# FFN products interleaved chunk by chunk, and a row-wise scratch for V, in a transformer layer on eight cores

**Profiler page.** How to read it: one execution, slowest core, us unless ns; L and a number is a source line. 1 busy time by engine, 2 the same in 40 slices (tenths; PEclk the granted TensorE clock), 3 DMA queues, 4 the chain that set the end, 5 groups by cost and what they waited for, 6 DMA issues and landing times.

```text
span 3686.8 us, 45287 instructions; the slowest of 8 cores (3673.9 to 3686.8 us)
## 1 busy us (share of the span) xinstructions
PE 2930.7 (79%) x14338; PEld 1301.9 (35%) x14338; DVE 2464.1 (67%) x4170; ACT 1393.8 (38%) x1794; POOL 314.3 (9%) x878
## 2 busy tenths in 40 slices
PE   0866647676666782999999999999999999999997
PEld 0332223233332340334434433433433433443443
DVE  1444444445554644788888788788788778888876
ACT  0565536666666450322322222222232232232232
POOL 1000000000000000111111111111111111111110
PEclk9978878888788896999999999999999999999999
DMA  9588875887777426344344344344334334434422
GB/s 152 103 170 160 169 135 125 132 155 142 151 132 138 76 47 191 59 83 81 66 84 86 61 86 83 64 82 83 70 77 83 75 72 83 80 67 83 86 58 61
DMA packets 864877, 367.64 MB, mean 100 GB/s; under 512 B 806464, under 2 KB 820800, under 8 KB 863232
## 3 DMA queue, kind: packets, MB, share of 16 engines
q1 hardware_dynamic: 829552, 280.57, 42.1%
q10 hardware_dynamic: 27648, 75.51, 7.7%
q0 software_dynamic: 7440, 8.66, 1.7%
HBM read 196.88 MB, written 75.50 MB: 74 GB/s over the span
## 4 chain that ended last, share of the span: by engine, by line
PE 39%; DVE 26%; issue 11%; DMA 11%; ACT 6%; SPq 5%; POOL 1%; DVEq 1%; ACTq 0%; POOLq 0%
PE pF L475 15%; PE pH L463 13%; PE pj L368 6%; DMA tT<-tn 4%; DVE hb L796 4%; PE pY L449 4%; DMA vscr<-vn 4%; DVE gm L801 4%; ACT gi L595 3%; SPq L198 2%; DVE gq L816 2%; SPq L191 1%; DVE pT L663 1%; PE pj L383 1%; DVE bnz L767 1%
## 5 line engine op out<-in xcount | busy, mean ns | idle before, releaser
L463 PE MATMUL pH<-w,uT 128*128 128x512 fp8e4 x4096 | 939.7, 380 | 178.0 <-DVE hb L796 161.2
L475 PE MATMUL pF<-w,gT 128*128 128x512 fp8e4 x4096 | 896.7, 380 | 5.7 <-DMA gT<-gi 5.7
L590 ACT ACTIVATE hb<-hb 128x512 f32<-128x512 f32 x512 | 321.5, 628 | 1439.1 <-DVE hb L796 1439.1
L368 PE MATMUL pj<-tT,wq 128*128 128x512 bf16 x2048 | 515.5, 412 | 163.3 <-DMA tT<-tn 92.7
L463 PEld LDWEIGHTS pH<-w,uT 128*128 128x128 bf16 x4096 | 384.2, 98 | 723.4 <-issue 301.1
L475 PEld LDWEIGHTS pF<-w,gT 128*128 128x128 bf16 x4096 | 401.2, 98 | 490.9 <-issue 9.2
L796 DVE SCALAR_TENSOR_TENSOR hb<-pH,k,b1b 128x512 f32<-128x512 f32 x512 | 378.4, 739 | 6.9 <-PE pH L463 6.6
L368 PEld LDWEIGHTS pj<-tT,wq 128*128 128x128 bf16 x2048 | 201.7, 104 | 461.9 <-issue 292.8
L801 DVE TENSOR_REDUCE gm<-hb 128x1 f32<-128x512 f32 x512 | 347.4, 678 | 15.0 <-ACT hb L590 15.0
L408 PE MATMUL pO<-pT,vh 128*64 128x128 bf16 x1024 | 59.6, 283 | 284.4 <-DVE oT L673 159.8
L383 PE MATMUL pj<-wq,tT 128*128 128x512 bf16 x1024 | 261.7, 414 | 16.4 <-DVE vn L639 9.6
(11 more groups left out here) (89 smaller groups left out, 2579.8 us busy)
## 6 DMA issues: line engine op xcount, KB each, us to landing
xs<-x SPq DMA_DIRECT2D x128, 256.0 KB
wst<-w1T ACTq DMA_DIRECT2D x64, 512.0 KB
wst<-w2T ACTq DMA_DIRECT2D x64, 512.0 KB
xb<-x SPq DMA_DIRECT2D x128, 256.0 KB, 4.2
out<-fb SPq DMA_DIRECT2D x128, 256.0 KB, 3.4
vscr<-vn SPq DMA_DIRECT2D x128, 128.0 KB, 3.3
vh<-vscr SPq DMA_DIRECT2D x64, 256.0 KB, 4.3
oscr<-oT SPq DMA_DIRECT2D x8, 2048.0 KB, 9.1
```

What stands on the lines that cost most here:

```text
L368: ins = t.matmul(pj[:, n % 2, :], wq[:, et, 128 * k:128 * k + 128], tT[st % 2][:, et, :], start=(et == 0), stop=(et == 7))
L463: ins = t.matmul(pH[:, n % 4, :], uT[b % 2][:, et, :], w1[:, et, 512 * ch:512 * ch + 512], start=(et == 0), stop=(et == 7))
L475: ins = t.matmul(pF[:, 512 * half:512 * half + 512], gT[c % 2][:, kt, :], w2[:, kt, 512 * half:512 * half + 512], start=(kt == 0), stop=(k ...
L590: s.activation(hb[:, 512 * c:512 * c + 512], hb[:, 512 * c:512 * c + 512], ACT.Gelu).then_inc(SM["gE"], 1)
```

**Timings so far.**

| what | value |
|---|---|
| time, median of 3 runs | 3683.44 us |
| profiled execution: its own time | 3688.38 us |
| profiled execution: span of its slowest core (core 1) | 3686.8 us |
| TensorE busy | 2930.7 us, 79% |
| VectorE busy | 2464.1 us, 67% |
| ScalarE busy | 1393.8 us, 38% |
| granted TensorE clock, mean of core 1 | 0.932 |
| chain that ended last, by engine | PE 39%, DVE 26%, issue 11%, DMA 11%, ACT 6%, SPq 5% |
| of it: DMA tT<-tn, DMA vscr<-vn | 4%, 4% |
| DMA packets under 512 B, of all | 806,464 of 864,877 |

**Task.**

```python
# x: (8, 8192, 1024), 16 heads of 64
def attn(x):
    qkv = layernorm(x) @ Wqkv.T + bqkv
    q, k, v = split_heads(qkv)                # each (8, 16, 8192, 64)
    energy = einsum('nqhd,nkhd->nhqk', q, k)  # q, k: the 16 heads; h: the 8,192 positions,
    p = softmax(energy / 32)                  # so each position attends among its own heads
    out = einsum('nhql,nlhd->nqhd', p, v)     # (8, 16, 8192, 64)
    return out.reshape(8, 8192, 1024) @ Wo.T + bo

def bitlinear(x, w, b):                       # int8-like rows, ternary weights
    return act_quant(rmsnorm(x)) @ weight_quant(w).T + b

def ffn(x):
    h = gelu(bitlinear(x, w1, b1))            # 1024 -> 4096
    return bitlinear(h, w2, b2)               # 4096 -> 1024

z   = x + layernorm(attn(x))
out = z + layernorm(ffn(layernorm(z)))
```

**Patch.** In the FFN the loop over the eight chunks is now around both products: each pH chunk of tile it is followed by four of the 32 row blocks of pF of tile it-2 (it was it-1, after all of pH). The loop is one iteration longer. VectorE's quantization of tile it-1 moves from the end of iteration it-1 to iteration it, behind f_evac and y_add, and out_row, z_row and z_stats stand together ahead of the second pH chunk. SyncE issues the gT transpose first. zb has five buffers instead of three, and the small tiles are packed into fewer ones.

In attention, vscr holds for each tile and each l (the parity of the partition) 64 whole rows of V of 2 KB. The two writes store whole rows, and the read gathers heads in two DMAs, one for each l, where it was one.

```diff
-    vscr = nc.dram_tensor("vscr", [nt, 16, 128, D], BF16, kind="Internal").ap()
+    vscr = nc.dram_tensor("vscr", [nt, 2, 64, E], BF16, kind="Internal").ap()
...
-                dst = vscr[T].rearrange("g (t h l) d -> (g t) l h d", t=4, l=2)
                 for l in range(2):
-                    sp.dma_start(out=dst[:, l], in_=vn[T % 2][l:128:2, :]
+                    sp.dma_start(out=vscr[T, l], in_=vn[T % 2][l:128:2, :]
                                  ).then_inc(SM["vW%d" % (T % 2)], 16)
...
-                sp.dma_start(out=vh[T % 6][:], in_=vscr[T].rearrange("g q d -> q g d")
-                             ).then_inc(SM["vR%d" % (T % 6)], 16)
+                for l in range(2):
+                    sp.dma_start(out=vh[T % 6][l:128:2], in_=vscr[T, l].rearrange("(g t) (h d) -> (t h) g d", t=4, d=D)
+                                 ).then_inc(SM["vR%d" % (T % 6)], 16)
...
             # sync_prog
-            for it in range(-1, nt + 2):
+            for it in range(-1, nt + 3):
...
+                q = it - 1
+                if 0 <= q < nt:
+                    sp.wait_ge(SM["gR"], q + 1)
+                    if q >= 2:
+                        sp.wait_ge(SM["fR"], q - 1)
+                    sp.dma_start_transpose(gT[q % 2][:], gi[:]).then_inc(SM["gTd%d" % (q % 2)], 16)
-                a = it - 2
+                a = it - 3
...
-                if 0 <= it < nt:
-                    sp.wait_ge(SM["gR"], it + 1)
-                    if it >= 2:
-                        sp.wait_ge(SM["fR"], it - 1)
-                    sp.dma_start_transpose(gT[it % 2][:], gi[:]).then_inc(SM["gTd%d" % (it % 2)], 16)
...
             # tensor_prog
-                y, b, c = it + 1, it, it - 1
+                y, b, c = it + 1, it, it - 2
...
-                if 0 <= b < nt:
-                    t.wait_ge(SM["uTd%d" % (b % 2)], 16 * (b // 2 + 1))
...
-                    for ch in range(8):
+                for ch in range(8):
+                    if 0 <= b < nt:
+                        if ch == 0:
+                            t.wait_ge(SM["uTd%d" % (b % 2)], 16 * (b // 2 + 1))
...
-                if 0 <= c < nt:
...
-                    for kt in range(32):
+                    if 0 <= c < nt:
...
+                        for kt in range(4 * ch, 4 * ch + 4):
+                            for half in range(2):
+                                ins = t.matmul(pF[:, 512 * half:512 * half + 512], gT[c % 2][:, kt, :],
+                                               w2[:, kt, 512 * half:512 * half + 512],
+                                               start=(kt == 0), stop=(kt == 31))
+                        if ch == 7:
+                            ins.then_inc(SM["fR"], 1)
...
             # vector_prog
+            for it in range(-1, nt + 3):
+                a, b, y = it - 3, it, it + 1
                 if 0 <= a < nt:
                     f_evac(a)
                 if y < nt:
                     y_add(y)
+                if 0 <= it - 1 < nt:
+                    g_quant(it - 1)
                 if 0 <= b < nt:
                     h_evac(b, 0)
                 if 0 <= a < nt:
                     out_row(a)
...
                 if y < nt:
                     z_row(y)
+                    z_stats(y)
+                for c in range(1, 8):
+                    if 0 <= b < nt:
+                        h_evac(b, c)
+                        g_max(b, c - 1)
+                    if c == 5 and y < nt:
+                        u_quant(y)
                 if 0 <= b < nt:
...
                     g_max(b, 7)
-                    g_quant(b)
```

More of the change, by code:

```diff
@@ L115, in build_program @@
             yb = tile(bctx, "yb", [128, E])
-            zb = [tile(bctx, "zb%d" % i, [128, E]) for i in range(3)]
+            zb = [tile(bctx, "zb%d" % i, [128, E]) for i in range(5)]
             uq = tile(bctx, "uq", [128, E], F16)
@@ L128, in build_program @@
             gm = tile(bctx, "gm", [128, 8])
[L129 to L151, removed]
+            mvy = [tile(bctx, "mvy%d" % i, [128, 2]) for i in range(2)]
+            mvz = [tile(bctx, "mvz%d" % i, [128, 2]) for i in range(2)]
+            mvf = [tile(bctx, "mvf%d" % i, [128, 2]) for i in range(2)]
+            cy = [tile(bctx, "cy%d" % i, [128, 1]) for i in range(6)]
+            k2 = [tile(bctx, "k2_%d" % i, [128, 1]) for i in range(6)]
+            two = tile(bctx, "two", [128, 14])
+            ry, rz, ra, rf, rg, ssg, k1 = ([two[:, 2 * n + i:2 * n + i + 1] for i in range(2)] for n in range(7))
+            pts = tile(bctx, "pts", [128, 8])
+            pt = [pts[:, i:i + 1] for i in range(8)]
+            sv = tile(bctx, "sv", [128, 10])
+            cf, amx, mcl, rcl, cca, ccb, gmx, gcl, grc, gca = (sv[:, i:i + 1] for i in range(10))
         with ExitStack() as pa:
@@ L322, in pool_prog @@
             nh = nhalf[:, 0:1]
-            for it in range(-1, nt + 2):
-                a, b, y = it - 2, it, it + 1
+            for it in range(-1, nt + 3):
+                a, b, y = it - 3, it, it + 1
                 if 0 <= a < nt:
                     g.wait_ge(SM["dF"], a + 1)
-                    own.done(g.tensor_scalar(pt[0][:], mvf[a % 4][:, 1:2], EPS, None, ALU.add))
+                    own.done(g.tensor_scalar(pt[0][:], mvf[a % 2][:, 1:2], EPS, None, ALU.add))
                     own.wait()
-                    g.tensor_tensor(rf[a % 4][:], pt[0][:], nh, ALU.pow).then_inc(SM["pRf"], 1)
+                    g.tensor_tensor(rf[a % 2][:], pt[0][:], nh, ALU.pow).then_inc(SM["pRf"], 1)
                 if y < nt:
                     g.wait_ge(SM["dY"], y + 1)
-                    own.done(g.tensor_scalar(pt[1][:], mvy[y % 4][:, 1:2], EPS, None, ALU.add))
+                    own.done(g.tensor_scalar(pt[1][:], mvy[y % 2][:, 1:2], EPS, None, ALU.add))
                     own.wait()
-                    g.tensor_tensor(ry[y % 4][:], pt[1][:], nh, ALU.pow).then_inc(SM["pRy"], 1)
+                    g.tensor_tensor(ry[y % 2][:], pt[1][:], nh, ALU.pow).then_inc(SM["pRy"], 1)
                     g.wait_ge(SM["dZ"], y + 1)
-                    own.done(g.tensor_scalar(pt[2][:], mvz[y % 4][:, 1:2], EPS, None, ALU.add))
+                    own.done(g.tensor_scalar(pt[2][:], mvz[y % 2][:, 1:2], EPS, None, ALU.add))
                     own.wait()
-                    own.done(g.tensor_tensor(rz[y % 4][:], pt[2][:], nh, ALU.pow))
+                    own.done(g.tensor_tensor(rz[y % 2][:], pt[2][:], nh, ALU.pow))
                     own.wait()
-                    own.done(g.tensor_tensor(pt[3][:], mvz[y % 4][:, 1:2], rz[y % 4][:], ALU.mult))
+                    own.done(g.tensor_tensor(pt[3][:], mvz[y % 2][:, 1:2], rz[y % 2][:], ALU.mult))
                     own.wait()
-                    own.done(g.tensor_tensor(pt[4][:], pt[3][:], rz[y % 4][:], ALU.mult))
+                    own.done(g.tensor_tensor(pt[4][:], pt[3][:], rz[y % 2][:], ALU.mult))
                     own.wait()
@@ L347, in pool_prog @@
                     own.wait()
-                    g.tensor_tensor(ra[y % 4][:], pt[6][:], rz[y % 4][:], ALU.mult).then_inc(SM["pRz"], 1)
+                    g.tensor_tensor(ra[y % 2][:], pt[6][:], rz[y % 2][:], ALU.mult).then_inc(SM["pRz"], 1)
                 if 0 <= b < nt:
                     g.wait_ge(SM["sQ"], b + 1)
-                    own.done(g.tensor_scalar(pt[7][:], ssg[b % 4][:], 1.0 / FF, EPS, ALU.mult, ALU.add))
+                    own.done(g.tensor_scalar(pt[7][:], ssg[b % 2][:], 1.0 / FF, EPS, ALU.mult, ALU.add))
                     own.wait()
-                    g.tensor_tensor(rg[b % 4][:], pt[7][:], nh, ALU.pow).then_inc(SM["pRg"], 1)
+                    g.tensor_tensor(rg[b % 2][:], pt[7][:], nh, ALU.pow).then_inc(SM["pRg"], 1)
         def tensor_prog(t):
@@ L402, in attend @@
                 t.wait_ge(SM["tD"], T + 1)
-                t.wait_ge(SM["vR%d" % (T % 6)], 16 * (T // 6 + 1))
+                t.wait_ge(SM["vR%d" % (T % 6)], 32 * (T // 6 + 1))
                 t.wait_ge(SM["oE"], T)
@@ L453, in tensor_prog @@
                     ins.then_inc(SM["yR"], 1)
-                if 0 <= b < nt:
-                    t.wait_ge(SM["uTd%d" % (b % 2)], 16 * (b // 2 + 1))
-                    if b == 0:
-                        t.wait_ge(SM["w1L"], 16)
-                    for ch in range(8):
+                for ch in range(8):
+                    if 0 <= b < nt:
+                        if ch == 0:
+                            t.wait_ge(SM["uTd%d" % (b % 2)], 16 * (b // 2 + 1))
+                            if b == 0:
+                                t.wait_ge(SM["w1L"], 16)
                         n = 8 * b + ch
@@ L466, in tensor_prog @@
                         ins.then_inc(SM["hR"], 1)
-                if 0 <= c < nt:
[L468 to L472, removed]
-                    for kt in range(32):
[L474 to L478, removed]
+                    if 0 <= c < nt:
+                        if ch == 0:
```

(75 more changed lines are left out.)

**Estimate beforehand.** The prediction took TensorE to pace the FFN, with VectorE close behind, and several overlapping waits and chains to hold attention. It summed 3683 - 145 (FFN) - 75 (V's scratch) = 3463 us, between 3385 and 3545, with 0.90 for faster by over 2%.

**Effect.** New time over old: 0.9447, so faster.

The changed kernel takes 3481.44 us (median of 4 runs; 3469.3 the lowest), against 3683.44 before: a ratio of 0.9447, with an interval of 0.9399 to 0.9495. Some executions of any of these kernels run with a lower granted clock on one die and take longer; the ratios leave them out and rest here on 3678.23 and 3683.44 us before and 3469.3, 3481.43 and 3481.45 us after. The prediction was 3463 us.

What follows compares the result with a forecast made beforehand.

Steps and rivals of the forecast that it cites:

- The FFN's term: FFN: interleaving ends TensorE's 2.6 us wait per tile for pH's eviction; 161 us over 62 tiles, counted as 145.
- One more iteration of start-up: FFN loop: the added iteration gives back about 10 us of the 161 us saved.
- The term of V's scratch: Attention: V's write in 2 KB rows, not 128-byte pieces, saves 75 us, under half of two waits (115 and 86 us).
- The rival: FFN: VectorE delivers uT late, tile back to 34.2 us; ends near 3690 us; chances 0.08 within 2%, 0.02 slower.
- Its other half: Attention: two half-sized reads of V cost what the shorter write saves; with late uT, ends near 3690 us.

**Why the prediction was nearly right in sum, and wrong in both of its terms.**

The main cause of the gain is the FFN's order of work. The prediction read the FFN as paced by TensorE, with a wait of 2.6 us a tile for VectorE's eviction of the first product, and said that interleaving the two products would end it. It did. The tile's period fell from 34.2 to 31.08 us, the wait from 163 us in a stretch of 2150 us to 4.7 in one of 1900, and 196 of the 207 us saved on the slowest core lie in the FFN. With the transposes replaced by copies in both kernels the FFN lost the same 197 us, so the landing of the transposes had no part in it.

**Both halves are needed.** This was run on kernels whose DMA transposes were replaced by copies; there the FFN takes 2236 us before the change and 2040 after it. With VectorE's new order and the second product two tiles late, but the two products apart, it took 2533 us: four chunks fill the four PSUM banks and the fifth waits behind the evictions and the quantization. With the products interleaved but VectorE in its old order it took 2553 us, because the single accumulator of the second product wasn't evicted until VectorE had waited 4 us for the power and had quantized. Each half alone is worse than neither. Two parts of the change were in all of these kernels and were not taken back by themselves: the second product two tiles late instead of one, and the larger set of buffers. That the quantization would fill VectorE's wait for the power was right too: that wait went from 253 us to 1.3.

**The FFN's term was too small: 145 us forecast, 196 measured.** The mechanism was right and the size was not. The step that failed took TensorE's busy time of 31.6 us a tile as the floor that is left when the wait of 2.6 us goes. A row's length includes the tail of its last product; 8 products after a gap read 1.89 us where unbroken groups of 8 start every 1.73 us. Without breaks the same 144 products take 31.08 us, which makes 3.1 us a tile and 193 for 62 tiles, where 2.6 and 161 were counted. One more iteration of start-up was to give back 10 us, and 6 more went without a reason (161 less 10 is 151, and 145 was counted). Neither showed: from the first to the last of the 64 transposes of the quantized rows the FFN got shorter by 195.7 us, of 196.3 in all, so what lies ahead of them and behind them cost the same as before.

**The term of V's scratch was too large: 75 us forecast, 11 to 14 measured** (10.6 on the slowest core, 13.8 on the median of the cores). The step that failed took "under half" of two waits, TensorE's 115 us for V's read and VectorE's 86 for V's write, as time to be had. They fell by about 20 us each. The packets were cheap: in the stretch from 92 to 1200 us the queue lost a third of its packets (278,871 to 179,802), and 5.3 points of its 48.9% share. And little of the waits was time to be had, although the chain that ended last gave V's write 4% of the span, about 147 us: with V's transfers cut to one 128-byte piece each (the transposes again being copies) V's waits fell from 88.5 us to 13.6, yet the kernel gained only 22 us, while other waits grew. Issuing V's writes from another queue, with all their bytes, gained as much, 23 us; both edits also take issuing time off SyncE, and no run tells that from the rest. Replacing the transposes by copies moved the start of the FFN by 67 us, so they weigh more in that stretch than V does. What sets the pace of attention as a whole was not settled.

**The rival**, that VectorE has too little to spare and delivers uT late, didn't come to pass: TensorE waited once, 4.7 us, in 1900 us. Its other half, that two smaller reads cost what the shorter write saves, didn't either: the attention stretch got shorter by 10.6 us.

The sum of 3463 us lay 18 below the measured 3481 because one term was 51 us short and the other 61 to 64 us too long. That the two nearly cancel is luck, and a good total is no evidence for its terms.

**What to carry to other kernels.**

Where one engine waits in bursts for another that is a little less busy over the whole period, spread the first engine's demand by interleaving two independent products, and move the other engine's work so that no eviction that the interleaved stream needs stands behind a wait; check each single accumulator, since the interleaving brings its next use forward. Take the floor of a stretch from the pitch of unbroken work (start to start), not from the busy times of broken groups. A wait listed for an engine isn't yet the price of its removal, and neither is a share of the chain that ended last. Where one engine paced the stretch, 2.6 us of listed wait a tile brought 3.1; where several engines and queues wait on each other, 75 us less of listed waits brought 22 to 28. Look at how long the queue's packets take, and at what stands ahead in the queue, before pricing a wait.

**What the runs showed of the hardware.**

- With the products interleaved and VectorE in its old order, TensorE stood still for 5.8 us; its granted clock then read 0.55 over the next 6.4 us, and 8 products took 3.57 us instead of 1.89, that is near 1.2 GHz instead of 2.4. In the kernel before the change, gaps of 0.6 to 1 us within a tile left the clock at 1.00. So that wait cost half as much again as its own length (5.8 us and then 2.8). The Trainium skill (TensorE: Matmul & The Clock Gate, "What's actually happening") names these two levels and says that the lower one is the default, which activity releases; the trace agrees: over the 20.75 us behind, all of them busy, the granted clock read 1.00.
- In the changed kernel's profiled execution all 8 cores held a granted clock of 1.00 from 1500 to 3400 us, with TensorE busy 1892 to 1899 of these 1900 us on each.
- A DMA transpose of 128 x 4096 two-byte elements held SyncE's issue for 5.0 us, a copy of the same bytes for 0.64 to 0.67 us. With copies instead of transposes in the kernel before, the queue's share of the DMA engines from 92 to 1200 us was 37.5% with 296,156 packets, against 48.9% with 278,871.
